# DVE's order within one step of an attention pipeline: the group sum moved ahead of the row maximum, the turned rows' low half moved behind it

**Trace summary.** How to read it: one execution, slowest core, us unless ns; L and a number is a source line. 1 busy time by engine, 2 the same in 40 slices (tenths; PEclk the granted TensorE clock), 3 DMA queues, 4 the chain that set the end, 5 groups by cost and what they waited for, 6 DMA issues and landing times.

```text
span 1139.9 us, 19279 instructions
## 1 busy us (share of the span) xinstructions
PE 991.2 (87%) x7000; PEld 822.3 (72%) x7000; DVE 681.2 (60%) x1505; ACT 592.0 (52%) x1108; POOL 731.4 (64%) x667
## 2 busy tenths in 40 slices
PE   0536986889898988898699999999999999999996
PEld 0213465777777777675588888888888888888885
DVE  5868665788888887666772544534444444344441
ACT  0112223787878788778453554444444445445442
POOL 3455244888888887889557566655766656656554
PEclk9968897999999999988899999999999999999998
DMA  8223689778887888720334644555445544455333
GB/s 220 74 74 116 132 197 130 123 131 145 139 149 131 147 140 128 131 85 30 120 84 74 141 91 113 107 108 116 82 110 109 106 115 86 110 119 96 75 55 37
DMA packets 105952, 127.62 MB, mean 112 GB/s; under 512 B 12289, under 2 KB 92161, under 8 KB 104833
## 3 DMA queue, kind: packets, MB, share of 16 engines
q1 hardware_dynamic: 81280, 92.81, 37.5%
q0 software_dynamic: 24576, 33.57, 18.0%
HBM read 79.67 MB, written 46.14 MB: 110 GB/s over the span
## 4 chain that ended last, share of the span: by engine, by line
PE 47%; POOL 1%; DVE 1%; issue 1%; ACT 0%; DMA 0%; POOLq 0%; DVEq 0%
PE y_ps L1378 15%; PE gate_ps L1356 15%; PE value_ps L1356 15%; PE xT_ps L1339 2%; POOL out L1311 1%; POOL x_rows L1301 0%; DVE hidden_lo L1460 0%; DMA x_rows<-normed_scratch,slot_row 0%; DVE xg_lo L1456 0%; DVE top_index L129 0%; DVE top_index_f L1491 0%; DVE hidden L1470 0%; ACT L1421 0%; DVE top L125 0%; DVE work L131 0%
## 5 line engine op out<-in xcount | busy, mean ns | idle before, releaser
L1311 POOL DMA_INDIRECT out<-y_rows,slot_row x128 | 204.9, 1601 | 176.2 <-ACT y_rows L1414 146.0
L344 POOL TENSOR_TENSOR probs_k<-probs_full,probs_k 128x512 f16<-128x512 f32 x192 | 222.5, 1166 | 66.4 <-ACT probs_k L806 64.1
L1470 DVE TENSOR_TENSOR hidden<-silu_g,value_ps 128x512 f32<-128x512 f32 x128 | 88.0, 687 | 294.2 <-PE value_ps L1356 160.9
L1421 ACT ACTIVATE silu_g<-gate_ps 128x512 f32<-128x512 f32 x128 | 76.5, 598 | 271.4 <-PE gate_ps L1356 271.4
L799 ACT ACTIVATE probs_full<-scoresT_ps,log 128x512 f32<-128x512 f32 x192 | 131.8, 686 | 87.3 <-PE scoresT_ps L603 72.9
L1301 POOL DMA_INDIRECT x_rows<-normed_scratch,slot_row x124 | 135.6, 1094 | 42.4 <-issue 37.2
L1378 PE MATMUL y_ps<-w_hi,hidden_hi 128*128 128x256 f32 x512 | 144.9, 283 | 1.2 <-DVE hidden_lo L1460 1.1
L1378 PE MATMUL y_ps<-w_hi,hidden_lo 128*128 128x256 f32 x512 | 144.5, 282 | 0.0
L1378 PE MATMUL y_ps<-w_lo,hidden_hi 128*128 128x256 f32 x512 | 144.4, 282 | 0.0
L806 ACT ACTIVATE probs_k<-probs_full 128x512 f16<-128x512 f32 x192 | 120.1, 626 | 0.0
L943 DVE TENSOR_REDUCE row_max<-scores_ps 128x2 f32<-128x512 f32 x128 | 86.9, 681 | 45.4 <-PE scores_ps L587 44.2
(11 more groups left out here) (232 smaller groups left out, 2372.2 us busy)
## 6 DMA issues: line engine op xcount, KB each, us to landing
w_raw<-in_L_ffn_w SPq DMA_DIRECT2D x48, 512.0 KB, 4.1
q_stack<-q_scratch SPq DMA_DIRECT2D x96, 128.0 KB, 4.9
k_stack<-k_scratch SPq DMA_DIRECT2D x96, 128.0 KB, 7.8
x_tile<-in_x SPq DMA_DIRECT2D x4, 1024.0 KB, 5.1
h_scratch<-rec_tile SPq DMA_DIRECT2D x4, 1024.0 KB, 3.9
hacc<-h_scratch SPq DMA_DIRECT2D x4, 1024.0 KB, 5.5
q_scratch<-q_hi SPq DMA_DIRECT2D x16, 256.0 KB, 2.4
q_scratch<-q_lo SPq DMA_DIRECT2D x16, 256.0 KB, 2.7
```

The source lines that it names most:

```text
L344: G.tensor_tensor(probs(b, 1, n), pf[N % 3][:].rearrange("p (a q) -> p a q", a=4 if n % 3 == 2 else 2), probs(b, 0, n), ALU.subtract).then ...
L1311: G.indirect_dma_start(out=rows, out_offset=bass.IndirectOffsetOnAxis(ap=sel.idx[:, c, j, e:e + 1], axis=0), in_=ys[U % 2][:, j, :], in_of ...
L1421: A.activation(sg[ft % 2][:], GP[ft % 2][:], ACT.Silu).then_inc(silu_done, 1)
L1470: V.tensor_tensor(hf[ft % 2][:], sg[ft % 2][:], VP[ft % 2][:], ALU.mult).then_inc(hf_done, 1)
```

**Starting point.**

| what | value |
|---|---|
| median of 3 runs | 1138.15 us (1136.15 to 1140.46) |
| the profiled execution, its own time | 1141.65 us |
| span of its trace | 1139.9 us |
| PE busy | 991.2 us, 87% of the span |
| DVE busy | 681.2 us, 60% |
| ACT busy | 592.0 us, 52% |
| POOL busy | 731.4 us, 64% |
| mean granted TensorE clock | 0.957 |

**Task.**

```python
q = jnp.einsum('bse,hde->bshd', x, Wq) + bq
k = jnp.einsum('bse,hde->bshd', x, Wk) + bk
v = jnp.einsum('bse,hde->bshd', x, Wv) + bv
mask = jnp.triu(jnp.full((s, s), -jnp.inf, dtype=x.dtype), k=1)
scores = (jnp.einsum('bqhd,bkhd->bhqk', q, k) + mask) * inv_scale
attn = jax.nn.softmax(scores, axis=-1)
out = jnp.einsum('bhqk,bkhd->bqhd', attn, v)
```

**Patch.** The order of three pieces of code in DVE's step is changed. `outputs`, which stood behind the maximum, now stands ahead of it, in all four phases in which it is due. The low half `xT_lo`, which stood first in its step, now stands behind the maximum. No instruction is added or taken away, no size and no semaphore count changes.

```diff
                         V.memset(V1[3][:, :, :, 3 * HD:VW], 1.0).then_inc(filled, 1)
-                    b, r = due(t, XT + 2)
-                    if r == 0:
-                        v.wait_ge(xT_hi, b + 1)
-                        V.tensor_tensor(xT[1][:], MA[:], xT[0][:].bitcast(F32), ALU.subtract).then_inc(xT_lo, 1)
+                    b, r = due(t, EX + 7)
+                    if b >= 0 and r % 3 == 0:
+                        outputs(b, r // 3)
                     b, r = due(t, MT + 2)
...
                     b, r = due(t, 0)
                     if b >= 0:
                         max_scores(b, r)
-                    b, r = due(t, EX + 7)
-                    if b >= 0 and r % 3 == 0:
-                        outputs(b, r // 3)
+                    b, r = due(t, XT + 2)
+                    if r == 0:
+                        v.wait_ge(xT_hi, b + 1)
+                        V.tensor_tensor(xT[1][:], MA[:], xT[0][:].bitcast(F32), ALU.subtract).then_inc(xT_lo, 1)
                     b, r = due(t, QP + 3)
```

**Estimate beforehand.** A loop of waits bounds the period, chiefly PE's for `rden`, 2.00 of 2.38 idle us; 1.4 + 14.4 + 0 + 0.6 = 16.4 us off the median 1138.15 gives about 1122, range 1116 to 1131.

**Outcome.** Change in run time: -1.2%.

The changed kernel took 1124.69 us as the median of 4 runs (1123.43 to 1127.43), against 1137.15 us (1135.99 to 1140.46) for the kernel before on the same chips: a ratio of 0.9877, 95% interval 0.9852 to 0.9901. The profiled execution's span fell from 1139.9 to 1125.6 us, by 14.3 us, the medians by 12.5: the profiled execution before stood 3.5 us above its median, the one now 2.7.

The account below looks back on a forecast made before the run.

Parts of the forecast that it names:

- Phase 5 and 6: Sum and maximum fit into DVE's idle 1.32 us in phase 5; PE's whole 1.29 us wait in phase 6 is gained.
- rival 4: Slower: `xT_lo`, behind a maximum needing PE's scores, becomes the wait; at worst case priced 8 us lost, 1146; chance 0.05.
- The pair L999: Phase 7 on DVE: starts at 315.30, held until POOL's running instructions end, ends 317.30 instead of 318.46, about 2.0 us long.
- Phase 9: PE's wait for `rden` there falls from 0.71 to 0.26 us; with phase 6 the period gains 1.74 us.
- The period: Attention pipeline's period falls by 1.6 us, from 22.74 to 21.0 to 21.4 us.
- rival 3: Gain handed back: POOL or ACT takes the place, or the stage's own chain ends it; 0 to 5 us, 1133 to 1138; chance 0.13.
- The other phases: Phases 11, 2 and 8 and two early steps count 0, with floor and ceiling of 0 and 0.2 us a period.
- The sum over the program: First stall 1.4 us, nine periods 14.4, nothing at 427 us, 0.6 at 452.87: together 16.4 us.
- At 427 us: The lone `rden` stall there gains nothing: ACT has 2.19 us of other functions unbroken, and PE waits for ACT next.
- Behind it: The last stall, at 452.87 us, gains between 0 and its 1.30 us; 0.6 was taken.
- Moves forward with it: Choosing rows and the experts start when the pipeline ends and move forward with it, keeping the 16.4 us gain.
- mere slowing: Phase 7: POOL only slows L999, the pair takes 2.44 us from any start; gain 1.30 us a period, 1124.5, within the forecast.

Follow-up runs that it names:

- a: Kernel before with only the sum (`outputs`) moved ahead of the maximum, `xT_lo` still first in DVE's step; 1123.26 us, ratio 0.9879.
- e: The full change plus the pair L999 of the first layer norm one step later, behind the sum; 1122.42 us, 0.9853 of the kernel before.
- b: Kernel before with only `xT_lo` moved, behind both the maximum and the sum; 1125.07 us, ratio 0.9890.
- d: Kernel before with the sum ahead of the maximum in phases 8, 11 and 2 only, phase 5 as before; 1136.54 us, ratio 0.9994.
- g: The full change plus `xT_hi` ahead of ACT's exponentials in phase 4; 1127.24 us, 0.9886 of the kernel before.
- m: The full change with four `probs_full` buffers instead of three; 1117.89 us, 0.9810 of the kernel before.
- o: The full change plus POOL's addition to `hacc` ahead of the low half in phase 4; 1122.48 us, 0.9864 of the kernel before.
- c: The full change in phase 5 only, the sum behind the maximum elsewhere as before; 1129.06 us, 0.9920 of the kernel before.
- i: Kernel before with only ACT's list changed, `xT_hi` ahead of the exponentials in phase 4; 1131.92 us, ratio 0.9923.
- p: The full change plus four buffers, POOL's `hacc` addition first and the pair L999 one step later; 1119.26 us, 0.9840 of the kernel before.
- r: The full change plus four buffers and the pair L999 one step later, the addition as it was; 1120.69 us, 0.9851 of the kernel before.
- j: The full change with L999 reading and writing its columns as even and odd ones; 1123.18 us, 0.9855 of the kernel before.

**Why the prediction was right, and where it was not.**

1. **Phase 5 and 6.** Forecast: both moves fit into the wait, `xT_lo` starts 0.0 to 0.1 us later, and the whole 1.29 us is gained. Found: 0.18 us of DVE's wait left, and PE's wait for `rden` gone, but 0.27 us for `xT_lo` in its place. I had written that the cover was thin. The sum and the maximum were in time. PE's mask product L610 started 0.34 us behind the start of `xT_lo` before (312.17, 311.83) and starts 0.11 us ahead of it now (302.43, 302.54): the transposes of phase 3 and all of PE's work behind them come about 0.5 us sooner (point 4), ACT's `xT_hi` does not, and `xT_lo` starts 3.58 us behind the transposes instead of 3.11. By the prediction's own signs this wait, over 0.2 us, spoke for rival 4, but the row shows DVE waiting for ACT, not for the scores of the maximum.
2. **The pair L999.** Forecast: a start 0.72 us ahead of the end of POOL's instruction, an end 0.15 us behind L404, 2.0 us long. Found: 0.75, 0.15 and 2.07 us. The holding, read from the earlier trace rows, decided correctly here and again in a (1.60 us, 0.15 us behind). Run e shows that it was not what set the final period.
3. **Phase 9.** Forecast 0.26 us of wait left, measured 0.46 to 0.50.
4. **The period.** Forecast 1.6 us less (1.74 less 0.13 for POOL), 21.0 to 21.4; measured 1.47 less. The number agrees partly by luck, since two errors cancel. The pieces of one period on PE, from start to start, in us (from phase 5's L610 at 312.17, 302.43, 301.04, 303.50 and 304.64):

| piece | before | the change | a | b | d |
|---|---|---|---|---|---|
| L610 of phase 5 to `times_v` of phase 9 | 7.75 | 6.50 | 6.73 | 6.65 | 7.57 |
| from there to the product that waits for `router_hidden` | 5.62 | 5.89 | 5.66 | 5.62 | 5.62 |
| from there to the transposes of phase 3 | 5.92 | 5.40 | 5.41 | 5.92 | 5.47 |
| from there to L610 of phase 5 | 3.44 | 3.45 | 3.45 | 3.44 | 3.44 |

Up to phase 9 the change gains 1.25 us, not 1.74: 0.29 go to the wait for `xT_lo` and 0.20 to the longer one for `rden`. From there to `router_hidden` it loses 0.27, where 0.13 was forecast for ACT and POOL. But ahead of the transposes it gains 0.52, where the prediction had 0 and a ceiling of 0.2. Of rival 3, that POOL takes the place, so much is true that ACT's waits for POOL grew, which was its sign, and that PE's wait for `router_hidden` went from 0.20 to 0.62 us; g, m and o bear it out.
5. **The other phases.** Counted at 0, for "PE does not wait there now". That step was wrong. PE waited in phase 3 for `v_rest`, which stood behind the maximum and the sum in phase 2. In the kernel before:

```profile
330.67 0.64 DVE L1156 TENSOR_TENSOR v_rest<-mix_a_ps,bv_bcast 128x512 f32<-128x512 f32 x1
330.51 0.39 PE L610 MATMUL scoresT_ps<-maskT,identb 128*128 128x512 bf16 x1
330.90 0.36 PE L632 MATMUL out_ps<-v_ones,probs_k 128*128 128x49 bf16 x8
331.46 0.63 PE L718 MATMUL mix_a_ps<-ident,hn 128*128 128x128 f32 x4 [0.19 <-DVE v_rest L1156]
```

And with the change:

```profile
319.37 0.68 DVE L1156 TENSOR_TENSOR v_rest<-mix_a_ps,bv_bcast 128x512 f32<-128x512 f32 x1
319.78 0.39 PE L610 MATMUL scoresT_ps<-maskT,identb 128*128 128x512 bf16 x1
320.01 0.36 PE L632 MATMUL out_ps<-v_ones,probs_k 128*128 128x49 bf16 x8
320.22 0.64 PE L718 MATMUL mix_a_ps<-ident,hn 128*128 128x128 f32 x4
```

The transposes stand 0.95 us behind L610 before and 0.44 now. In every profile with the sum behind the maximum in phase 2 (before, b, c, i) PE waits 0.2 us for `v_rest`; in none of the others does it. The list of waits shows 0.2 us of the 0.5; the rest lies in the starts of L632 and L718. The orders of phases 2, 8 and 11 were not tried apart.
6. **The sum over the program.** By the start of `xT_lo` at 409.70 us (425.54 before) the program was 15.8 us ahead, where 1.4 + 14.4 = 15.8 had been forecast. The agreement is partly chance: 3.7 us had come by the second of these starts (217.96 against 221.66), where I had counted 1.4, and 0.9 of them were there before the first stall (198.62 against 199.49). Nine periods brought 12.1 us, 1.35 each, one of them only 0.7 because PE waited 0.78 us there for `negmax_lo`.
7. **At 427 us** nothing was to be gained; 1.5 us were lost: from 409.70 to 436.54 it is 26.8 us, before 25.3. ACT's unbroken run was as forecast, and PE waits 2.59 us for it instead of 1.14, but b waits 2.33 us there and takes 25.3 as well. What goes with the loss in all fourteen profiles is the granted clock of this stretch: 25.3 us at 1.00 (before, b), 25.5 at 0.93 (a, d, i, m, p, r), 26.2 to 26.8 at 0.87 (the change, c, e, g, j, o).
8. **Behind it** 0.6 us was forecast and 2.4 came, so that the experts begin 16.7 us sooner, against 16.4.
9. **"Moves forward with it"** failed too. From the first L1339 to the end the kernel before took 580.6 us, the changed one 583.0: 2.4 us are given back. The windows of the first 12 us of the experts, of the kernel before, of the change and of b:

```profile
559.30:571.30 12.00, 10.32 (x52) 8.45 (x53) 9.83 (x32) 3.97 (x8) 3.79 (x4) 1.00 0.53 177
```

```profile
542.60:554.60 12.00, 10.75 (x43) 8.48 (x44) 8.31 (x27) 3.19 (x6) 3.79 (x4) 0.72 0.53 177
```

```profile
545.60:557.60 12.00, 10.32 (x52) 8.45 (x53) 9.84 (x32) 3.98 (x8) 3.79 (x4) 1.00 0.53 177
```

PE did 43 instructions there instead of 52, at a mean granted clock of 0.72 instead of 1.00.

The prediction of the time was 1122 us, the result 1124.7 and inside its range. The experts began 16.7 us sooner where the sum had 16.4; 14.3 show in the span, for 2.4 are given back behind L1339, and 12.5 in the medians, since the two profiled executions stand differently to theirs.

**What to carry over.**

When an engine's list stalls on one input, look first at what stands behind the wait and is ready; the gain of pulling it forward is read from the next user's wait, but the two halves of a swap often remove one stall, so they do not add up. Do not set a place to nothing because the list of waits has little there: compare starts, as in phase 3, which gave 0.5 us of 1.47. Follow a removed stall round the whole period until a second loop closes: here waits of PE for ACT and of ACT for POOL grew, and a fourth buffer took about 0.2 us off again; what sets the rest was not found. Compare stages from a point inside the trace, for what ran ahead of this stage differed by up to 5.6 us. And a stage that begins sooner does not begin alike: check its granted clock before counting its time as unchanged.

**What the runs showed of the hardware.**

The mean granted clock over the first 12 us of the experts differs between the profiles, and the time from there to the end follows it in all fourteen:

| clock over the first 12 us | kernels | us from the first L1339 to the end |
|---|---|---|
| 1.00 | before, b, e, o | 580.5 to 581.1 |
| 0.86 to 0.88 | a, c, p | 581.5 to 581.7 |
| 0.72 | the change, d, g, i, j, m, r | 582.7 to 583.0 |

The program behind that point is the same in all of them. In windows of 3 us the clock of the kernel before is 0.50 (1.2 instead of 2.4 GHz) from 540 to 549 us and 1.00 from 552 us, ahead of L1339 at 559.3; in the changed kernel it is 0.50 from 523 to 532 and again from 544 to 550 us, behind L1339 at 542.6. In both, PE was busy for 1.1 to 2.4 us of most of the 3 us windows in and around these stretches. So about 2.4 us of a result of 12.5 hang on where a low stretch falls, not on the work that was changed. No run varied the clock alone: that it is the cause is inferred from the table.

DVE's L999 was held in every place looked at until 0.15 us behind the end of the POOL instruction that was running, with starts from 0.3 to 1.2 us ahead of that end. Where POOL stood idle, at 429.73 us before and at 413.15 with the change, the pair takes 0.73 us; where POOL stops after the first of the two (380.45 with the change, POOL's end at 381.63) the pair ends 0.48 us behind it. That is a hold and no mere slowing, the other reading that the prediction had priced. POOL's own instructions were hardly longer for it, 1.20 us instead of 1.16.
